# Reordering the first loads and the index projections of a sparse-attention layer

### Which function is being tuned?

```python
xn = _layernorm(x, axis=-1)
iq = (xn @ idx_wq_w).reshape(b, s, 16, 128)          # index queries
ik = xn @ idx_wk_w                                   # index keys
iw = xn @ idx_weights_w * 16 ** (-0.5)
idx_scores = einsum('bqn,bnqk->bqk', iw, relu(einsum('bqnd,bkd->bnqk', iq, ik))) * 128 ** (-0.5)
_, topk_idx = top_k(where(causal, idx_scores, -inf), 128)
q = (rmsnorm(xn @ q_a_w) @ q_b_w)                    # 32 heads of 128 + 64 (rope)
kv = rmsnorm((xn @ kv_a_w)[..., :64]) @ kv_b_w
attn = softmax(where(topk_mask & causal, scores(q, kv, rope), -inf))
s = (attn @ v) @ o_w
g = silu(xn @ W_base.T + b_base + lora_of_top2_experts(xn))
out = x + s * g
```

### Which lines change?

The transfers are issued in another order: all four pieces of key rows lead (`wown` behind the first two of them), then `ikw`, then the first part of the index-query weights. The host hands the key rows over with the partition first, so that a partition's two rows in a piece lie side by side in memory. On TensorE the first half of the index keys stands between the transposes of tiles 4 and 5, the second half behind the transposes, and all four parts of the index queries behind that; ScalarE and VectorE take the results in the same new order.

```diff
 sync:
             sp.dma_start(xown[:, :], A["xown"]).then_inc(s_xo, 16)
-            sp.dma_start(wown, A["wown"]).then_inc(s_wown, 16)
-            xv = A["x"].rearrange("(t p) d -> p t d", p=P)
             def key_rows(k):
-                sp.dma_start(xin[:, 2 * k:2 * k + 2, :], xv[:, 2 * k:2 * k + 2, :]).then_inc(s_x[k], 16)
+                sp.dma_start(xin[:, 2 * k:2 * k + 2, :], A["x"][:, 2 * k:2 * k + 2, :]).then_inc(s_x[k], 16)
             key_rows(0)
             key_rows(1)
+            sp.dma_start(wown, A["wown"]).then_inc(s_wown, 16)
+            key_rows(2)
+            key_rows(3)
+            sp.dma_start(ikw, A["ikw"]).then_inc(s_ikw, 16)
             index_weights(0)
-            key_rows(2)
-            sp.dma_start(ikw, A["ikw"]).then_inc(s_ikw, 16)
-            key_rows(3)
 scalar:
-            index_queries(0)
+            def index_keys(k):
+                act.wait_ge(s_ik, k + 1)
+                copy(ikh[:, k * 512:(k + 1) * 512], ps[:, 3 + k, :]).then_inc(s_ikh, 1)
             transposed(1)
             ...
             normed(8, 2)
-            index_queries(1)
-            transposed(5)
-            transposed(6)
             act.wait_ge(s_pjc, 1)
             nc.scalar.activation(qn[:, :], pj[:, 0:QR], ACT.Square, accum_out=small[:, 48:49]).then_inc(s_sq, 1)
-            transposed(7)
-            transposed(8)
+            index_keys(0)
+            for t in range(5, NT + 1):
+                transposed(t)
             act.wait_ge(s_ms, 1)
             nc.scalar.activation(small[:, 50:51], small[:, 49:50], ACT.Sqrt).then_inc(s_rt, 1)
-            for k in range(2):
-                act.wait_ge(s_ik, k + 1)
-                copy(ikh[:, k * 512:(k + 1) * 512], ps[:, 3 + k, :]).then_inc(s_ikh, 1)
+            index_keys(1)
             act.wait_ge(s_logit, 1)
             nc.scalar.activation(small[:, 64:72], small[:, 56:64], ACT.Exp).then_inc(s_ex, 1)
+            index_queries(0)
+            index_queries(1)
             index_queries(2)
             index_queries(3)
 vector:
-            index_queries(0)
             ...
-            index_queries(1)
             index_keys(1)
             ...
-            index_queries(2)
-            index_queries(3)
+            for j in range(4):
+                index_queries(j)
 tensor:
             transposes(0)
             own_projections()
-            index_queries(0)
             for t in range(1, 5):
                 transposes(t)
-            index_queries(1)
+            index_keys(0)
             for t in range(5, NT + 1):
                 transposes(t)
-            index_keys(0)
             index_keys(1)
+            index_queries(0)
+            index_queries(1)
 host:
-        "x": x, ...
+        "x": x.reshape(NT, P, HID).transpose(1, 0, 2), ...
```

More of the change, by code:

```diff
@@ L1246 @@
     shared = {
-        "x": x, "kvw": by_chunk(f["attn_kv_a_w"]), "ikw": by_chunk(f["attn_idx_wk_w"]),
+        "x": x.reshape(NT, P, HID).transpose(1, 0, 2), "kvw": by_chunk(f["attn_kv_a_w"]), "ikw": by_chunk(f["attn_idx_wk_w"]),
         "wown": by_chunk(np.concatenate([f["attn_q_a_w"], f["attn_idx_weights_w"], f["ffn_W_router"].T,
```

### Where does the old version spend its time?

How to read it: one execution, slowest core, us unless ns; L and a number is a source line. 1 busy time by engine, 2 the same in 40 slices (tenths; PEclk the granted TensorE clock), 3 DMA queues, 4 the chain that set the end, 5 groups by cost and what they waited for, 6 DMA issues and landing times.

```text
span 213.9 us, 4100 instructions; the slowest of 8 cores (205.3 to 213.9 us)
## 1 busy us (share of the span) xinstructions
PE 186.1 (87%) x1461; PEld 143.4 (67%) x1461; DVE 156.0 (73%) x365; ACT 130.4 (61%) x286; POOL 49.3 (23%) x54
## 2 busy tenths in 40 slices
PE   0579399999999999998978979988998999989864
PEld 0349396598889999762326857966785777767553
DVE  2285812567999999999997646667899778768653
ACT  2123505237886477699878697898565766666410
POOL 8000000000000251798972445471000000000000
PEclk9999859999999999999999999999999999999979
DMA  6998960999994067590480000000000000000001
GB/s 170 280 306 194 336 216 0 319 345 316 325 332 180 3 208 305 188 331 2 94 349 2 0 3 2 3 0 0 3 2 3 0 3 2 0 3 0 5 0 49
DMA packets 7476, 26.11 MB, mean 122 GB/s; under 512 B 1184, under 2 KB 1824, under 8 KB 6304
## 3 DMA queue, kind: packets, MB, share of 16 engines
q1 hardware_dynamic: 7456, 25.84, 36.9%
HBM read 25.58 MB, written 0.26 MB: 121 GB/s over the span
## 4 chain that ended last, share of the span: by engine, by line
PE 55%; ACT 14%; DMA 10%; issue 8%; DVE 7%; SPq 5%; ACTq 0%
PE ps L931 48%; DMA ireg<-in_iqw 7%; PE ps L1172 6%; ACT treg L628 4%; DMA spare<-in_vow 3%; SPq L315 3%; DVE treg L897 2%; ACT treg L470 2%; ACT Qh L470 2%; ACT pairw L470 2%; DVE Sm L872 2%; SPq L302 1%; ACT treg L584 1%; DVE wearly L905 1%; DVE On L881 1%
## 5 line engine op out<-in xcount | busy, mean ns | idle before, releaser
L470 ACT ACTIVATE treg<-ps 128x384 f16<-128x384 f32 (+4 forms) x56 | 26.1, 504 | 19.8 <-PE ps L1172 19.5
L872 DVE CUSTOM_DVE_ANT_0 Sm<-ps,xreg 128x128 f32<-128x128 f32 (+7 forms) x32 | 24.1, 755 | 11.5 <-ACT xreg L470 7.5
L897 DVE TENSOR_TENSOR treg<-ps,treg 128x384 f16<-128x384 f32 (+3 forms) x48 | 25.1, 551 | 8.5 <-ACT treg L470 8.4
L628 ACT ACTIVATE treg<-Sm,nmax 128x128 f32<-128x128 f32 (+7 forms) x32 | 24.8, 775 | 3.6 <-DVE nmax L872 3.5
L1172 PE MATMUL ps<-ident,treg 128*128 128x128 f32 x144 | 22.0, 280 | 3.5 <-ACT treg L628 3.1
L931 PE MATMUL ps<-xoT,ireg 128*128 128x128 f32 x128 | 19.5, 326 | 4.3 <-DMA ireg<-in_iqw 4.3
L931 PEld LDWEIGHTS ps<-xoT,ireg 128*128 128x128 f32 x128 | 19.1, 241 | 6.0 <-DMA ireg<-in_iqw 5.5
L931 PE MATMUL ps<-KTh,Qh 128*128 128x512 f32 (+3 forms) x48 | 20.2, 422 | 0.3 <-issue 0.3
L931 PE MATMUL ps<-ireg,pairw 128*128 128x512 f32 (+1 forms) x40 | 18.0, 569 | 2.8 <-ACT pairw L470 1.8
L844 DVE MAX8 top<-acc 128x8 f32<-128x1024 f32 x16 | 19.6, 1226 | 0.5
L846 DVE MATCH_REPLACE8 acc<-top,acc 128x1024 f32<-128x1024 f32 x16 | 19.3, 1208 | 0.0
(11 more groups left out here) (172 smaller groups left out, 369.1 us busy)
## 6 DMA issues: line engine op xcount, KB each, us to landing
ireg<-in_iqw SPq DMA_DIRECT2D x4, 1024.0 KB, 15.4
hreg<-in_headw SPq DMA_DIRECT2D x4, 1024.0 KB, 6.8
spare<-in_vow SPq DMA_DIRECT2D x6, 576.0 KB, 10.1
ireg<-in_vow SPq DMA_DIRECT2D x5, 576.0 KB, 10.6
xreg<-in_x SPq DMA_DIRECT2D x4, 512.0 KB, 12.1
pairw<-in_pairw SPq DMA_DIRECT2D x4, 512.0 KB, 7.2
hreg<-in_vow SPq DMA_DIRECT2D x3, 576.0 KB, 4.9
xreg<-in_vow SPq DMA_DIRECT2D x2, 576.0 KB, 6.5
```

What stands on the lines that cost most here:

```text
L470: return nc.scalar.activation(out, in_, ACT.Copy)
L628: nc.scalar.activation(Pr[i % 2][:, 0:n], Sm2[i % 2][:, 0:n], ACT.Exp, bias=nmax[:, i:i + 1], scale=-1.0, accum_out=den[:, i:i + 1]).then_ ...
L872: V.tensor_tensor_reduce(Sm2[i % 2][:, 0:n], src, mrep[:, mask_at(b):mask_at(b) + n], -SCALE, 3.0e38, ALU.add, ALU.min, nmax[:, i:i + 1]). ...
L897: V.tensor_tensor(PTl[:, n % NBUF, 0:nb * P], ps[:, bank, 0:nb * P], PTh[:, n % NBUF, 0:nb * P], ALU.subtract).then_inc(s_lo, 1)
```

### How fast was the old version?

| what | value |
|---|---|
| time, median of 3 (lowest to highest) | 216.44 us (216.31 to 216.79) |
| the profiled execution: its own time, span of its slowest core | 215.69 us, 213.9 us |
| spans of cores 0 to 7 | 213.9, 208.3, 210.1, 213.9, 213.1, 206.8, 211.2, 205.3 us |
| PE, DVE, ACT, POOL busy on core 0 | 87%, 73%, 61%, 23% |
| granted TensorE clock on core 0, 25.8 to 32.5 us | 0.54 |
| the same on core 7 | 1.00 |
| chain that ended last, core 0 | PE 55%, ACT 14%, DMA 10% (of it `ireg<-in_iqw` 7%) |
| moved by DMA on core 0, 8.78 to 14.8 us | 313 GB/s, engines busy all the time |

### What happened to the run time?

The edit saved 1.6% of the run time.

The changed kernel takes 212.72 us in the median of 6 runs (212.3 to 214.08), the kernel before 216.46 us (215.41 to 217.09): a ratio of 0.9839, 95% interval 0.9803 to 0.9875, so 1.6% or about 3.7 us faster.

What follows compares the result with a forecast made beforehand. TensorE was taken to bound the first stage, held up on slow cores by the index-query weights' transfer. A slowest-core span of 207.7 us plus 2.5 us, by which median time exceeds core 0's span, gave 210.2 us, range 207.6 to 213.6.

Steps and rivals of the forecast that it cites:

- The main cause: Second index-query part: core 0 idles 3.17 us for its weights, starting heads at 48.72 against core 7's 41.76, 7.0 us apart.
- filling the waits: First stage on TensorE: key transposes and index keys, needing no large weights, go where the waits for index-query weights were.
- The lower clock: Second index-query part: after its wait core 0 takes 6.72 us at the lower clock; core 7 keeps its clock, 3.84.
- The price at the front: Own projections: their weights come behind 1,024 KB of key rows, at 10.4 to 11.7 us instead of by 8.61.
- The way to the heads: Own projections to index heads: core 7's 33.15 us less its 1.64 wait, 31.5; heads at 41.9 to 43.2 us.
- The term for later clock dips: Slowest core's span: a microsecond for late start and later dips, above the fast cores' 205.3 and 206.8, giving 207.7 us.
- the time exceeds the span: Whole kernel: the median time lies 2.5 us above core 0's span, added to the slowest core's forecast span.

### Why was the prediction right, and where its sum was off?

**The main cause, as predicted.** In the kernel before, TensorE reached the second part of the index queries while that part's 1,024 KB of weights were still on their way, deep in the queue of loads. They landed between 21.8 and 27.9 us, depending on the core, and what stood behind them took 20.0 us at the full clock and up to 22.9 below it, so the first index heads started anywhere from 41.75 to 49.94 us. The time is that of the slowest core, so the latest landing counted. After the change the four parts of the index queries (14.2 us) run last, without a wait on any core, and the heads start at 42.71 to 45.15: the latest head comes 4.8 us earlier, the mean 1.9 us, and the two earliest of before come 1.5 to 1.8 us later. The kernel became 3.7 us faster, 212.72 us against 216.46, ratio 0.9839 (0.9803 to 0.9875).

**Both halves were needed, which the prediction did not say.** It spoke of the order of the work only as filling the waits. With the new order of transfers alone the kernel took 215.32 us, ratio 0.9957 (0.9916 to 0.9998): the first part of the queries then waits 2.5 to 3.4 us, and the heads start at 45.9 to 48.7. With the new order of work alone the heads started at 46.7 to 50.9 on the four cores read, since TensorE waited for key rows instead, and the mean span of a core rose from 210.7 to 213.9 us. In these runs the wait goes only where the work follows the order in which its data land.

**The lower clock: right as an effect, not the main cause.** Core 0 before stood idle for 3.17 us, and the next part then took 6.72 us, at a granted clock of 0.54 between 25.8 and 32.5 us, against 3.84 us on a core that kept the full clock; the two levels are 1.2 and 2.4 GHz. The Trainium skill, TensorE: Matmul & The Clock Gate, "What's actually happening", has the half rate as the state that idleness brings and activity releases. The trace agrees, with 0.54 behind 3.17 us of idleness. With idle products put into the two waits of the kernel before, 3.6 to 4.2 and 7.0 us of them, the parts behind them took 3.73 to 3.84 us on every core. But with shorter ones, about as long as the waits, the kernel took 217.01 us, ratio 0.9978 (0.9925 to 1.0031): the slowest core's weights still landed at 27.5 and its heads started at 49.1. The clock stayed low behind the waits of its two latest cores (5.28 and 5.47 us), so no run prices the clock alone on the core that decides. Read from the kernel before, the landing gates, and the clock added 1.6 to 2.9 us to it on five of the eight cores.

**The price at the front was the wrong step.** The prediction took the later landing of the own projections' weights as a cost of the new order of loads. The landing itself was nearly right: forecast 10.4 to 11.7 us, measured 10.49 to 12.51, on three cores above 11.7. But with these weights put back ahead of the key rows, and all else as changed, TensorE began the own projections by 8.9 us on seven of eight cores and the heads started at 44.1 to 48.1, not earlier, and the mean span of a core was 210.6 us against 209.0: it then waited 1.5 to 3.8 us for the key rows, and the clock fell behind that wait (0.64 on one core between 21.2 and 26.9 us; eight index-key products took 5.1 to 6.1 us on six cores, 3.67 at the full clock). Own weights and the first key rows must both land before the work goes on, so the wait exists in either order. In the changed order it lies ahead of the own projections, which took 3.97 to 4.96 us with the longer wait and 3.96 to 4.93 without, so there it costs no pace.

**The way to the heads was 31.6 to 33.1 us, forecast 31.5.** The forecast was core 7's way before, 33.15 us, less its wait of 1.64. Two waits were missed, which partly cancel. The same way held another 0.89 us for the first part of the index weights, and that went too. In its place each half of the index keys now stands right behind the transposes it needs and waits 0.78 us for ScalarE to copy the last of them, twice 0.78 us. The rest of the spread is mostly the pace of the own projections, 3.97 to 4.96 us. The longer way and the landing put the heads at 42.7 to 45.2 instead of 41.9 to 43.2.

**The term for later clock dips was too small.** A microsecond was allowed for them and the late start together. Behind the heads the best cores take 163.5 us, in every kernel run here. After the change the profiled execution's slowest core took 167.8 us: its last 16 products took 5.41 us where a core at the full clock took 3.72, and another stretch, with a 2.45 us wait for late weights up to 107.3 us and a granted clock of 0.79 behind it, cost 2.4 us, about half of it the wait. That core's head was at 44.52, so without the 4.3 us it would have ended at 208.0. Both dips occur before the change too (the one at the end on four cores, five after), on one or another core. Why a core is hit at the end and another is not, behind the same 0.97 us wait, these runs do not show.

**The sum.** 210.2 us was forecast, 212.72 measured, inside the range of 207.6 to 213.6; of the 6.2 us of gain 3.7 came. Two terms were too low. On the core that decided the profiled execution the head came 1.3 us behind the latest that was forecast (1.95 us on the latest core), and what came behind it cost 4.3 us where 1 was allowed. That execution was the slowest of the six; in the median one the slowest core's span is about 210.9 us, 3.2 above the 207.7 of the forecast. One term was too high: the time exceeds the span by 1.8 us (215.69 and 213.9 before, 214.08 and 212.3 after), not by 2.5, which mixed the median of all runs with one profiled span. So 0.7 us of the 3.2 was hidden by luck, and the total missed by 2.5.

**The layout of the key rows** does nothing to the first stage that shows: with it undone the own projections started at 10.6 to 12.5 and the heads at 42.9 to 45.7, and the mean span of a core was 209.3 us against 209.0. The two times of that kernel, 215.35 and 214.27 us, lie above all six of the changed one, so whether the layout helps the slowest core stays open. The Trainium skill, DMA: Bandwidth & Descriptors, "Specifications", gives about 358 GB/s of memory bandwidth for each core. The trace lies around that figure and for short stretches above it: in the stretches from 20 to 25.8 and from 25.8 to 32.5 us the changed kernel's loads ran at 299 to 371 GB/s on the cores whose transfer engines were over 90% busy, and at 391 GB/s on core 0 from 20 to 23 us.

### What carries over to other kernels?

Write the work of an in-order engine in the order in which its data land, and put what needs the largest and latest loads at the end of the stage: moving only the loads or only the work moved the wait to another place. On several cores, compare a landing across all of them, since the slowest core sets the time: here the second query weights' spread of 6.2 us was most of the 8.2 us between the first and the last head. Where a wait must exist, try its place: here it cost no pace ahead of the own projections (3.97 to 4.96 us behind the longer wait, 3.96 to 4.93 behind the shorter), and up to 2.4 us ahead of the transposes and index keys.

### What was not expected of the hardware?

The same load of the same program became usable at 21.8 us on one core and at 27.9 us on another, in one execution. Nor is it always the same core: core 7 had the shortest span in the profiled execution of the kernel before, 205.3 us, and the longest in another, 214.8 us. And the own projections, the first long run of products, were issued 0.57 us apart at first and faster towards their end on some cores (before the change 3.96 us for 8 on core 6, 4.92 on core 0), although the granted clock is recorded as 1.00 from the start: at the beginning of a run that column alone does not tell the pace, and the spacing of the products has to be read.
